# Cross attention over channels: batches turned a step ahead into three slots, other pairs, and loads in order of first use

## The diff under test

VectorE turns batch i+1 in step i, its four half turns standing behind small operations of the step, and the turned batches have three slots instead of two. The vector pairs are (6,7), (9,10), (11,12), (14,15). The output has five slots. Plain loads are issued near the step that first uses them, batch 0's g by ScalarE's queue, the stores a step later; a pair's x is issued one step ahead of its g. On TensorE the product y and the second half of the transposes change place with Gram halves and the products t, and in the first steps the products uv stand behind the first half of the transposes. Cut to its core, the diff:

```diff
-OUT_SLOTS = 4
+OUT_SLOTS = 5
+TURN_SLOTS = 3
-VECTOR_PAIRS = ((4, 5), (7, 8), (10, 11), (13, 14))
+VECTOR_PAIRS = ((6, 7), (9, 10), (11, 12), (14, 15))
-        xt = sb("xt", [P, 2, N])
-        gt = sb("gt", [P, 2, N])
+        xt = sb("xt", [P, TURN_SLOTS, N])
+        gt = sb("gt", [P, TURN_SLOTS, N])
...
+        issued_in = {2 + 2 * pair if pair < PAIRS else VECTOR_PAIRS[pair - PAIRS][1]: pair
+                     for pair in range(len(VECTOR_PAIRS))}
...
 @@ sync
-            sp.dma_start(g_raw[:, 0, first], ctx[0][:, first]).then_inc(g_first, 16)
...
-            load_turned(sp, x_turn, xz, xz_loaded, 0, (0, 2, 1, 3))
-            load_turned(sp, g_turn, gz, gz_loaded, 0, (0, 2, 1, 3))
             load_plain(4)
-            load_turned(sp, x_turn, xz, xz_loaded, 1, (0, 1))
-            load_turned(sp, g_turn, gz, gz_loaded, 1, (0, 1))
-            load_plain(5)
-            for i in range(3, B + 3):
-                ...pair_turned and both loads of a pair, where i == VECTOR_PAIRS[pair - PAIRS][1] + 1
-                if i + 3 < B:
-                    sp.wait_ge(x_lo_ready, i - 2)
-                    sp.wait_ge(g_lo_ready, i - 2)
-                    load_plain(i + 3)
-                if i >= 4:
-                    store(i - 4)
+            for i in range(2, B + 4):
+                for b in range(5, B):
+                    if i == max(2, b - 1 if b in on_vector else b - 3):
+                        if b >= RAW_SLOTS:
+                            sp.wait_ge(x_lo_ready, b - RAW_SLOTS + 1)
+                            sp.wait_ge(g_lo_ready, b - RAW_SLOTS + 1)
+                        load_plain(b)
+                x_pair, g_pair = issued_in.get(i), issued_in.get(i - 1)
+                if x_pair is not None:
+                    if x_pair >= PAIRS:
+                        pair_turned(sp, x_pair - PAIRS)
+                    load_turned(sp, x_turn, xz, xz_loaded, x_pair, (0, 1))
+                if g_pair is not None:
+                    load_turned(sp, g_turn, gz, gz_loaded, g_pair, (0, 1))
+                if i >= 5:
+                    store(i - 5)
 @@ tensor, step i (uv_product, y_product: the old lines as functions)
-                if 0 <= s < B:
-                    ...uv
+                if 0 <= s < B and l >= 0:
+                    uv_product(s)
                 if i in on_tensor:
                     turn_half(i, 0)
-                if 0 <= y < B:
-                    ...y
+                if 0 <= s < B and l < 0:
+                    uv_product(s)
+                if 0 <= y < B and i not in on_tensor:
+                    y_product(y)
                 if 0 <= g < B:
                     gram_half(g, 0)
+                if 0 <= y < B and i in on_tensor:
+                    y_product(y)
+                if i in on_tensor:
+                    turn_half(i, 1)
                 ...t products
-                if i in on_tensor:
-                    turn_half(i, 1)
                 if 0 <= g < B:
                     gram_half(g, 1)
 @@ scalar (the pair's quarters 2 and 3 as on sync: x in step i, g in step i + 1)
+            nc.scalar.dma_start(g_raw[:, 0, first], ctx[0][:, first]).then_inc(g_first, 16)
+            nc.scalar.dma_start(g_raw[:, 0, second], ctx[0][:, second]).then_inc(g_loaded[0], 16)
...
+                if i in on_tensor:
+                    copy_xt(i, 1)
                 ...t_hi
-                if i in on_tensor:
-                    copy_xt(i, 1)
 @@ vector, step i
                 ...scores, gram_lo
-                if i in on_vector:
-                    turn_half(i, 0, xz, xz_loaded, xt, xt_turned)
+                if i in on_tensor:
+                    copy_gt(i, 0)
                 ...row_inv, probs
-                if i in on_vector:
-                    turn_half(i, 0, gz, gz_loaded, gt, gt_ready)
-                    turn_half(i, 1, xz, xz_loaded, xt, xt_turned)
+                if i + 1 in on_vector:
+                    turn_half(i + 1, 0, xz, xz_loaded, xt, xt_turned)
                 ...y_sb
-                if i in on_vector:
-                    turn_half(i, 1, gz, gz_loaded, gt, gt_ready)
-                if i in on_tensor:
-                    copy_gt(i, 0)
+                if i + 1 in on_vector:
+                    turn_half(i + 1, 0, gz, gz_loaded, gt, gt_turned)
                 ...t_bank sum
                 if i in on_tensor:
                     copy_gt(i, 1)
+                if i + 1 in on_vector:
+                    turn_half(i + 1, 1, xz, xz_loaded, xt, xt_turned)
                 ...t_lo
+                if i + 1 in on_vector:
+                    turn_half(i + 1, 1, gz, gz_loaded, gt, gt_turned)
```

More of the change, by code:

```diff
@@ L121, in bass_cross_channel_attention @@
         xt_turned = sem("xt_turned")
-        gt_ready = sem("gt_ready")
+        gt_copied = sem("gt_copied")
+        gt_turned = sem("gt_turned")
         gram_done = sem("gram_done")
@@ L159, in pair_turned @@
             eng.wait_ge(xt_turned, 4 * pair + 4)
-            eng.wait_ge(gt_ready, 2 * VECTOR_PAIRS[pair][1] + 2)
+            eng.wait_ge(gt_turned, 4 * pair + 4)
         def x_turned_half(eng, b, half):
@@ L167, in x_turned_half, with g_turned_half @@
                 eng.wait_ge(xt_copied, 2 * on_tensor.index(b) + 1 + half)
+        issued_in = {2 + 2 * pair if pair < PAIRS else VECTOR_PAIRS[pair - PAIRS][1]: pair
+                     for pair in range(len(VECTOR_PAIRS))}
+        def g_turned_half(eng, b, half):
+            if b in on_vector:
+                eng.wait_ge(gt_turned, 2 * on_vector.index(b) + 1 + half)
+            else:
+                eng.wait_ge(gt_copied, 2 * on_tensor.index(b) + 1 + half)
+        first, second = slice(0, HALF), slice(HALF, N)
         def plain_loaded(eng, b, loaded):
@@ L209, in store @@
                 sp.dma_start(out[b], out_sb[:, b % OUT_SLOTS, :]).then_inc(out_stored[b % OUT_SLOTS], 16)
-            first, second = slice(0, HALF), slice(HALF, N)
             sp.dma_start(x_raw[:, 0, first], x[0][:, first]).then_inc(x_first, 16)
-            sp.dma_start(g_raw[:, 0, first], ctx[0][:, first]).then_inc(g_first, 16)
             sp.dma_start(x_raw[:, 0, second], x[0][:, second]).then_inc(x_loaded[0], 16)
-            sp.dma_start(g_raw[:, 0, second], ctx[0][:, second]).then_inc(g_loaded[0], 16)
             load_plain(1)
@@ L268, in turn_half @@
                 if n or half:
-                    pe.wait_ge(gt_ready, 2 * b + 1 if half else 2 * on_tensor[n - 1] + 2)
+                    pe.wait_ge(gt_copied, 2 * n + half)
                 turn(b, half, g_raw, g_first, g_loaded, gt_ps, gt_done)
@@ L273, in gram_half @@
                 x_turned_half(pe, b, half)
-                pe.wait_ge(gt_ready, 2 * b + 1 + half)
+                g_turned_half(pe, b, half)
                 if half == 0 and b >= 1:
@@ L278, in gram_half @@
                     cols = slice(t * TILE, (t + 1) * TILE)
-                    last = nc.tensor.matmul(gram_ps, xt[:, b % 2, cols], gt[:, b % 2, cols], start=(t == 0),
+                    last = nc.tensor.matmul(gram_ps, xt[:, b % TURN_SLOTS, cols], gt[:, b % TURN_SLOTS, cols], start=(t == 0),
                                             stop=(t == TILES - 1))
@@ L302, in last_parts, with uv_product, y_product @@
                     last.then_inc(half_done, 1)
+            def uv_product(s):
+                pe.wait_ge(gram_lo_ready, s + 1)
+                if s == 0:
+                    pe.wait_ge(wu_lo_ready, 1)
+                else:
+                    pe.wait_ge(uv_copied, s)
+                nc.tensor.matmul(uv_ps, gram_hi[:, :], wu_hi[:, :, :], start=True, stop=False)
+                nc.tensor.matmul(uv_ps, gram_hi[:, :], wu_lo[:, :, :], start=False, stop=False)
+                nc.tensor.matmul(uv_ps, gram_lo[:, :], wu_hi[:, :, :], start=False, stop=True).then_inc(uv_done, 1)
+            def y_product(y):
+                if y >= 1:
+                    pe.wait_ge(y_copied, y)
+                pe.wait_ge(probs_ready, y + 1)
+                for a, wv in enumerate((WVP, WVR)):
+                    last = nc.tensor.matmul(y_ps[:, a * P:(a + 1) * P], probs[:, a, :], w_sb[:, wv, :],
+                                            start=True, stop=True)
+                last.then_inc(y_done, 1)
             pe.wait_ge(warm_ready, 1)
@@ L385, in copy_xt @@
                 act.wait_ge(xt_done, 2 * on_tensor.index(b) + 1 + half)
[L386 to L392, removed]
+                if b >= TURN_SLOTS:
+                    act.wait_ge(gram_done, b - TURN_SLOTS + 1)
+                nc.scalar.copy(xt[:, b % TURN_SLOTS, half * HALF:(half + 1) * HALF], xt_ps[:, :]).then_inc(xt_copied, 1)
+            nc.scalar.dma_start(g_raw[:, 0, first], ctx[0][:, first]).then_inc(g_first, 16)
+            nc.scalar.dma_start(g_raw[:, 0, second], ctx[0][:, second]).then_inc(g_loaded[0], 16)
             for i in range(B + 4):
                 s, y, l = i - 2, i - 3, i - 4
-                pair = issued_in.get(i)
```

(31 more changed lines are left out.)

## What the kernel has to compute

```python
rgb = transpose(x); geo = transpose(ctx)            # (16, 1024, 128)
def heads(x, w):  return (x @ w.T).reshape(b, n, H, d).transpose(0, 2, 1, 3)
def xca(q, k, v):
    attn = softmax(einsum('bhni,bhnj->bhij', q, k) * scale, axis=-1)
    out = einsum('bhnd,bhde->bhne', v, attn)
    return out.transpose(0, 2, 1, 3).reshape(b, n, c)
res_p2r = xca(heads(rgb, wq_rgb), heads(geo, wk_point), heads(geo, wv_point)) @ proj_p2r.T
res_r2p = xca(heads(geo, wq_point), heads(rgb, wk_rgb), heads(rgb, wv_rgb)) @ proj_r2p.T
return transpose(rgb + res_p2r) + transpose(geo + res_r2p)
```

## Baseline

| | before |
|---|---|
| time, median of 3 runs | 139.81 us (138.76 to 141.02) |
| profiled execution: its time, its span | 139.92 us, 137.9 us |
| TensorE busy, weight loads | 123.4 us (90%), 111.4 us |
| VectorE, ScalarE, GpSimd busy | 71.3, 86.1, 77.2 us |
| DMA | 34.25 MB, mean 248 GB/s |
| granted TensorE clock, 45 to 50 us; elsewhere from 50 us on | 0.66; 1.00 |
| TensorE busy, of the 70 us from 50 to 120 us | 70.0 us |

### One profiled run, no edit

One profiled execution on the slowest core, in us unless ns is written; L12 is line 12 of the kernel. 1 busy time (PEld: TensorE's weight loads), 2 busy tenths in 40 slices (PEclk: granted clock), 3 DMA queues, 4 the chain that ended last, 5 costly groups with the idle time before them and its releaser, 6 DMA issues.

```text
span 137.9 us, 2676 instructions
## 1 busy us (share of the span) xinstructions
PE 123.4 (90%) x858; PEld 111.4 (81%) x858; DVE 71.3 (52%) x210; ACT 86.1 (62%) x194; POOL 77.2 (56%) x41
## 2 busy tenths in 40 slices
PE   7959879969992599999999999999999999979790
PEld 7838879868982598989898989898989898958560
DVE  0124255757750058696358696258696255353310
ACT  3133867765873427786967786967785967785341
POOL 5000668593756320959581959581959581959000
PEclk9999999999999689999999999999999999999999
DMA  4799999999999999999999999999603030300334
GB/s 138 250 373 417 283 226 232 227 277 288 259 349 378 367 349 322 249 209 312 421 374 341 316 206 353 412 411 415 247 12 152 5 152 0 157 0 0 152 155 152
DMA packets 16349, 34.25 MB, mean 248 GB/s; under 512 B 1360, under 2 KB 9680, under 8 KB 16336
## 3 DMA queue, kind: packets, MB, share of 16 engines
q1 hardware_dynamic: 13072, 30.94, 70.6%
q10 hardware_dynamic: 3264, 3.15, 8.2%
HBM read 25.69 MB, written 8.39 MB: 247 GB/s over the span
## 4 chain that ended last, share of the span: by engine, by line
PE 69%; DMA 17%; ACT 3%; DVE 2%; SPq 2%; issue 2%; POOL 2%; ACTq 0%; DVEq 0%
PE out_ps L299 24%; PE gram_bank L279 19%; DMA g_raw<-in_ctx_dram 17%; PE sy_bank L332 5%; PE gt_ps L258 5%; PE xt_ps L258 4%; PE t_bank L343 3%; PE sy_bank L359 2%; PE t_bank L344 2%; PE sy_bank L358 2%; ACT expd L407 2%; POOL x_lo L194 2%; PE uv_bank L322 1%; PE uv_bank L324 1%; PE uv_bank L323 1%
## 5 line engine op out<-in xcount | busy, mean ns | idle before, releaser
L194 POOL TENSOR_TENSOR x_lo<-x_raw,x_hi 128x1024 fp32r<-128x1024 f32 x16 | 38.0, 2374 | 45.0 <-ACT x_hi L375 45.0
L197 POOL TENSOR_TENSOR g_lo<-g_raw,g_hi 128x1024 fp32r<-128x1024 f32 x16 | 37.9, 2371 | 4.6 <-ACT g_hi L375 4.6
L279 PE MATMUL gram_bank<-gt,xt 128*128 128x128 f32 x256 | 34.4, 278 | 0.0
L279 PEld LDWEIGHTS gram_bank<-gt,xt 128*128 128x128 f32 x256 | 31.8, 195 | 0.0
L382 ACT COPY out_sb<-out_ps 128x512 f32<-128x512 f32 x32 | 18.6, 580 | 4.6 <-PE out_ps L299 3.1
L465 DVE COPY gt<-gt_ps 128x512 f32<-128x512 f32 x16 | 11.0, 688 | 14.6 <-PE gt_ps L258 14.6
L509 DVE COPY y_sb<-sy_bank 128x256 f32<-128x256 f32 x16 | 6.7, 421 | 22.8 <-PE sy_bank L332 22.8
L437 ACT CAST t_hi<-t_bank 128x256 fp32r<-128x256 f32 x16 | 6.0, 372 | 20.0 <-DVE t_bank L516 20.0
L407 ACT ACTIVATE expd<-scores,min_neg 128x128 f32<-128x128 f32 x32 | 12.6, 396 | 8.6 <-DVE min_neg L478 8.6
L375 ACT CAST g_hi<-g_raw 128x1024 fp32r<-128x1024 f32 x16 | 16.9, 1055 | 0.0
L375 ACT CAST x_hi<-x_raw 128x1024 fp32r<-128x1024 f32 x16 | 16.6, 1036 | 0.0
(11 more groups left out here) (49 smaller groups left out, 205.8 us busy)
## 6 DMA issues: line engine op xcount, KB each, us to landing
x_raw<-in_x_dram SPq DMA_DIRECT2D x15, 512.0 KB, 14.4
g_raw<-in_ctx_dram SPq DMA_DIRECT2D x15, 512.0 KB, 14.9
out_dram<-out_sb SPq DMA_DIRECT2D x15, 512.0 KB, 13.4
xz<-in_x_dram SPq DMA_DIRECT2D x10, 256.0 KB, 12.4
gz<-in_ctx_dram SPq DMA_DIRECT2D x10, 256.0 KB, 13.3
xz<-in_x_dram ACTq DMA_DIRECT2D x6, 256.0 KB, 15.5
gz<-in_ctx_dram ACTq DMA_DIRECT2D x6, 256.0 KB, 13.4
x_raw<-in_x_dram SPq DMA_DIRECT2D x2, 256.0 KB, 3.8
```

Source lines behind the costliest of these rows:

```text
L194: nc.gpsimd.tensor_tensor(x_lo[:, slot, :], x_raw[:, raw_slot, :], x_hi[:, slot, :].bitcast(F32), ALU.subtract).then_inc(x_lo_ready, 1)
L197: nc.gpsimd.tensor_tensor(g_lo[:, slot, :], g_raw[:, raw_slot, :], g_hi[:, slot, :].bitcast(F32), ALU.subtract).then_inc(g_lo_ready, 1)
L279: last = nc.tensor.matmul(gram_ps, xt[:, b % 2, cols], gt[:, b % 2, cols], start=(t == 0), stop=(t == TILES - 1))
```

## Forecast, written ahead of the run

Load waits were taken to bound the kernel from 25 to 53 us, TensorE's products after that. Sum: 139.8 - 7 - 1 + 2 + 1, about 134.5 us; predicted 134.2 us, 8 in 10 between 130.8 and 138.2.

## On the chip

The kernel now needs 3.2% less time.

| | before | changed |
|---|---|---|
| time, median | 139.78 us (138.76 to 141.02) | 134.86 us (134.75 to 135.13) |
| ratio | 1 | 0.9675, 95% interval 0.9621 to 0.9728 |
| span of the profiled execution | 137.9 us | 133.0 us |
| TensorE busy | 123.4 us (90%) | 123.2 us (93%) |
| bytes moved | 34.25 MB | 34.25 MB |

A forecast was written before the change was run, and what follows sets the result against it.

The forecast's parts named there:

- the early wait: Steps 4 to 6, waits in step 6 for batch 6's x_raw and g_raw plus reduced clock: most of 7 us removed.
- the products moved at the start: Start of the kernel: products moved in between the start's waits should give some 1 us more.
- the crowd on VectorE: Steps 5, 8 and 13: two PSUM copies and four turns, t_lo last, cost 0.3 to 0.5 us each, 1 us in sum.
- the late pair: Step 5: pair 0's last quarters may land late and hold y_sb and t_hi behind the turn; 2 us allowed.
- the strongest contrary case of the forecast: Transfers' total rate holds the kernel; wait moves to steps 8 to 13, time ends at 139.5 us; within 2% had 0.18.

## Review

### Why the time came out inside the forecast, and which terms did not

The forecast was 134.2 us (130.8 to 138.2), from 139.8 us by: 7 us of early load wait removed, 1 us gained at the start, 2 us lost to late loads of the first turned pair, 1 us lost to a crowded VectorE. These terms make 134.8 us; the forecast wrote about 134.5 and then 134.2, and gave no reason for the difference. The time was 134.86 us, a ratio of 0.9675 (0.9621 to 0.9728).

Three terms came out at their size: the early wait (6.9 us against 7), the products moved at the start (0.9 against 1) and the crowd on VectorE (1.1 against 1). One did not: the late pair cost nothing instead of 2 us. Two effects were missing from the sum: 1.1 us gained by the first loads, and 3.0 us lost in four steps where a PSUM copy stands ahead of the probabilities. That the total is so close is luck: 3.1 us of gain too little and 3.0 us of loss left out cancelled.

**Main cause: the early waits for loads went, through the order of the loads and the pairs together.** Before, steps 4 to 6 took 27.5 us for products that take 20.6 us. Putting the change's pairs, load and store order on both queues and output slots into the kernel before, with the old order of work on TensorE, ScalarE and VectorE, gave 131.85 us, ratio 0.954 (0.945 to 0.964), and steps 4 to 6 ran from 24.09 to 46.43 us, 22.34 us for two tensor steps and a vector one (8.03 + 8.03 + 6.28), with no wait for a load. At the beginning of step 16 (114.47 us before, 106.46 us in that kernel) the 8.0 us between are 1.1 us of earlier start and 6.9 us of early wait. It moves the same 34.25 MB, and its DMA engines are busy until about 100 us (97 us before), so it was not the transfers' rate over the whole kernel but what came first that was behind the wait.

The forecast had the size of this term right and its place only in part: it laid all of it on step 6. In the trace of the kernel before, 1.3 us of it lie in step 4, which takes 7.6 us instead of 6.28: VectorE waits there for the turned load of g, and with y_sb behind it in program order TensorE waits too.

```profile
29.05 0.71 DVE L458 STREAM_TRANSPOSE gt<-gz 128x512 f32<-128x512 f32 x1 [1.93 <-DMA gz<-in_ctx_dram]
30.71 0.49 PE L343 MATMUL t_bank<-w_sb,y_sb 128*128 128x128 f32 x2 [1.07 <-DVE y_sb L509]
```

The other 5.6 us lie in step 6, which takes 13.7 us instead of 8.03: TensorE waits for both plain maps of batch 6, 3.9 us in sum.

```profile
44.66 0.63 PE L258 MATMUL xt_ps<-ident,x_raw 128*128 128x128 f32 x4 [2.46 <-DMA x_raw<-in_x_dram]
46.70 1.09 PE L258 MATMUL gt_ps<-ident,g_raw 128*128 128x128 f32 x4 [1.42 <-DMA g_raw<-in_ctx_dram]
```

TensorE was busy for 0.8 us of the four from 42 to 46 us; from 46 to 48 us its granted clock was 0.54, near the lower of its two levels (1.2 GHz; 1.00 is 2.4 GHz), and from 48 to 50 us 0.61. The four transposes of g behind the wait took 1.09 us there, and 0.60 us at 1.00.

**Neither half did it alone.** The new pairs alone left the time as it was (138.72 us, ratio 1.002, 0.987 to 1.018), because batch 4 was still queued behind the first turned pair and TensorE needed it in step 4, where it waited 2.17 us for x and 1.92 us for g. Moving only the early plain loads ahead of the second turned pair gave 142.08 us (ratio 1.025, 1.003 to 1.046): step 6 no longer waited, but step 9 did, 5.0 us for x and 0.9 us for g, as the next batch for TensorE stood behind the next turned pair. It was no gain, and not clearly a loss, as the times of the kernel before beside it reach from 137.35 to 143.01 us. That is the strongest contrary case of the forecast (the wait moves to a later step and ends at 139.5 us), seen in a kernel that has only part of the change. The changed kernel escapes it: it issues the plain load of a batch that TensorE turns three steps ahead of use and ahead of the turned pair of the same step, all through the loop. Which of its load rules matters most was not taken apart.

**The start gained 2.0 us, not 1: the first loads were left out.** Step 4 begins at 23.18 us instead of 25.17. About 1.1 us is the first loads, as step 4 began at 24.09 us with the loads and pairs alone: g of batch 0 goes out on ScalarE's queue, the sync queue begins its issue of batch 1's g at 2.11 us instead of 3.06, and this load lands at 9.11 instead of 10.14 us. The Trainium skill, page "DMA: Bandwidth & Descriptors", section "Issuing engines are not separate DMA queues", says that starting DMAs on several engines at once "will only save the time on the sequencer it takes to initiate the DMA"; the traces agree, with 0.95 us saved at the issue and 1.03 at the landing. The other 0.9 us comes with the new order of products, which the forecast had at 1 us (read from the traces, not tried by itself). The old order's 1.5 us of waits of uv for gram_lo are gone where the transposes stand ahead of uv.

**The late turned pair cost 0, not 2 us.** The forecast took it that the last quarters of the first pair would land after step 5 needed them. From 24 to 115 us TensorE waits for no DMA in the changed kernel, and VectorE's waits list none at all. The last quarters of the first pair went out on ScalarE's queue at 17.90 and 18.88 us, no turned load of that kernel took more than 16.6 us from issue to landing, and VectorE's first turn begins at 37.16 us. In the kernel before, the first pair was turned from 25.8 us on, and there it was late: this wait is the 1.3 us of step 4 above.

**The new order of work cost 4.1 us: the 1 us that was forecast, and 3.0 us where the forecast had not looked.** It had counted VectorE's copies and turns in three steps, and not asked what stands behind a copy that has to wait.

- In the four tensor steps that carry an output (8.78 us instead of 8.03, 3.0 us in sum) the first PSUM copy of gt stands ahead of probs on VectorE. It waits for TensorE's transposes of the same step. In step 4 VectorE idled 3.32 us ahead of the copy, which begins at 27.25 us; probs, the operation that makes the probabilities, ends at 28.47 us; and TensorE's y product, which needs them, waited 0.5 us and then took 0.68 instead of 0.45 us in the chain of waits. With this copy alone put behind probs, the steps went to 8.02 to 8.04 us and the time to 132.28 us (132.1 to 133.88). The 2.6 us gained are less than 3.0, and where the rest went is open: in the profiled execution, the slowest of four (133.88 us), a turned load of g came 2.25 us late for VectorE near 93 us and cost TensorE 1.5 us, but the other three have no trace. The Trainium skill, page "TensorE: Matmul & The Clock Gate", section "Architectural detail: the array is 16× 32×32, not 1× 128×128", calls the queues of ScalarE and VectorE strict FIFO; the trace agrees: nothing passed the copy in the 3.32 us in which it waited.
- The three vector steps behind a tensor step take 6.77, 6.59 and 6.59 us instead of 6.28 (1.1 us). In the trace VectorE still has the second copy, a turn of 0.70 us, t_lo and another turn to do when the next step's scores are ready; scores begin at 42.08 us, where the products for them began at 40.12 and 40.35, and probs ends beyond TensorE's need. In step 6 the output products take 3.00 us instead of 2.80, as one of them waits for t_lo, and the y product behind probs 0.68 instead of 0.45 us; in steps 9 and 14 nearly all of the 0.31 us lies at the y product. So the loss is the one that was forecast, at about its size, but t_lo is the smaller part of it. The excess is absent with the old order of work (6.28 us behind a tensor step), and stayed with only the copy moved (6.77 us); which of VectorE's operations matters is read from the trace and was not tried by itself.

The sum by the traces: 7 us (6.9) less for the wait, 2.0 less for the start, 4.1 more for the new order, 0 for late pairs, makes 4.8 us less, and the span fell from 137.9 to 133.0 us.

### What to carry to other kernels

Where several kinds of loads share a queue, list for each load the step that first uses it and issue by that list through the whole loop: a partial reordering moves the wait to the next load that stands behind a big early one. On an engine that works in program order, an operation that waits for this step's product belongs behind the small ones whose inputs are ready, even if its own result is wanted early; look for a long idle time directly ahead of a copy, followed by what the busiest engine waits for. When a change brings less than the removed wait, compare the length of one undisturbed step before and after: here 8.03 against 8.78 us showed the loss at once.

### What the runs showed of the hardware that was not expected

The duration of a DMA issue was no fixed cost. In the kernel before, the sync queue's issue of a 512 KB load took 0.43 us at 2.58 us and 5.56 us at 23.37 us, with the same form; with the early order changed, two issues of 256 KB took 8.59 us together. The queue matters: in the changed kernel the 256 KB quarters of the turned pairs took 0.33 to 5.65 us to issue on the sync queue, and 0.32 to 0.34 us in all 16 issues on ScalarE's queue, which moved 4.72 MB in all against 29.36 MB. That the length shows how much is ahead in the same queue fits these numbers, but no run tested it. What the timelines do show is that all that follows in program order, stores too, waits behind a long issue.
